# Attention's mix on TensorE: five of a block's ten tiles in the fifth pair, one in the first, four between the shift products of the fourth

**Trace summary.** One profiled execution on the slowest core, in us unless ns is written; L12 is line 12 of the kernel. 1 busy time (PEld: TensorE's weight loads), 2 busy tenths in 40 slices (PEclk: granted clock), 3 DMA queues, 4 the chain that ended last, 5 costly groups with the idle time before them and its releaser, 6 DMA issues.

```text
span 1844.3 us, 21682 instructions
## 1 busy us (share of the span) xinstructions
PE 1596.9 (87%) x8385; PEld 1334.4 (72%) x8385; DVE 835.8 (45%) x1262; ACT 452.6 (25%) x788; POOL 317.6 (17%) x321
## 2 busy tenths in 40 slices
PE   0886996665999999984599998999999989999994
PEld 0886885565878787863378887787888778888883
DVE  6785555454677777754522224433111143233322
ACT  3672111332233333313411112212001131121110
POOL 3000000006555565603510000001000010000000
PEclk9996997895799998986789999999999999999997
DMA  0235432335343434305522222422422252232321
GB/s 10 82 109 189 146 136 96 130 78 151 91 121 114 124 113 124 114 7 210 177 97 97 100 75 93 159 95 95 151 90 75 83 182 97 84 129 101 128 97 45
DMA packets 100476, 202.58 MB, mean 110 GB/s; under 512 B 24775, under 2 KB 58847, under 8 KB 100379
## 3 DMA queue, kind: packets, MB, share of 16 engines
q1 hardware_dynamic: 77274, 126.43, 20.8%
q0 software_dynamic: 23104, 74.83, 12.3%
HBM read 147.29 MB, written 53.92 MB: 109 GB/s over the span
## 4 chain that ended last, share of the span: by engine, by line
PE 43%; DVE 3%; DMA 3%; ACT 2%; DVEq 2%; issue 1%; POOL 0%; SPq 0%; POOLq 0%; ACTq 0%
PE layers_y_ps L1660 27%; PE layers_sum_ps L1624 14%; PE layers_turn_ps L1643 2%; ACT layers_w_hi L1707 1%; DMA layers_raw<-in_L_gnn_W_neigh 1%; DMA layers_raw<-in_L_gnn_W_self 1%; DVE layers_w_lo L1774 1%; DVE layers_y L710 1%; DVEq L1812 1%; ACT layers_plain L1740 1%; DVEq L1818 0%; DVE layers_ln_stats L704 0%; DMA layers_counts<-counts_d 0%; DVEq L705 0%; DVE layers_turned_lo L1782 0%
## 5 line engine op out<-in xcount | busy, mean ns | idle before, releaser
L1138 POOL DMA_INDIRECT attention_got<-xl_d,attention_src x200 | 214.2, 1071 | 527.5 <-DMA attention_src<-in_src_held 382.1
L1660 PE MATMUL layers_y_ps<-layers_w_hi,layers_turned_hi 128*128 128x512 f32 x840 | 270.6, 404 | 11.4 <-DVE layers_turned_lo L1782 11.4
L1817 DVE TENSOR_TENSOR layers_y<-layers_y_ps,layers_side 128x1024 f32<-128x1024 f32 x50 | 61.2, 1224 | 482.7 <-PE layers_y_ps L1660 480.7
L1660 PE MATMUL layers_y_ps<-layers_w_lo,layers_turned_hi 128*128 128x512 f32 x840 | 265.7, 398 | 0.0
L1660 PE MATMUL layers_y_ps<-layers_w_hi,layers_turned_lo 128*128 128x512 f32 x840 | 265.0, 397 | 0.0
L1624 PE MATMUL layers_sum_ps<-layers_parts_hi,layers_counts 128*128 128x512 f32 x600 | 190.7, 400 | 7.8 <-POOL layers_parts_lo L1571 5.9
L1660 PEld LDWEIGHTS layers_y_ps<-layers_w_hi,layers_turned_hi 128*128 128x128 f32 x840 | 160.6, 195 | 44.3 <-DVE layers_turned_lo L1782 12.9
L1660 PEld LDWEIGHTS layers_y_ps<-layers_w_lo,layers_turned_hi 128*128 128x128 f32 x840 | 162.5, 193 | 35.1
L1624 PE MATMUL layers_sum_ps<-layers_parts_lo,layers_counts 128*128 128x512 f32 x600 | 187.3, 394 | 0.0
L1660 PEld LDWEIGHTS layers_y_ps<-layers_w_hi,layers_turned_lo 128*128 128x128 f32 x840 | 162.0, 193 | 34.7
L1624 PEld LDWEIGHTS layers_sum_ps<-layers_parts_hi,layers_counts 128*128 128x128 f32 x600 | 112.4, 191 | 30.8 <-issue 6.6
(11 more groups left out here) (253 smaller groups left out, 2288.5 us busy)
## 6 DMA issues: line engine op xcount, KB each, us to landing
layers_counts<-counts_d SPq DMA_DIRECT2D x30, 640.0 KB, 3.8
attention_dst_wide<-in_dst_held SPq DMA_DIRECT2D x20, 640.0 KB, 4.3
layers_rest<-x_d SPq DMA_DIRECT2D x23, 512.0 KB, 3.7
self_d<-layers_y POOLq DMA_DIRECT2D x20, 512.0 KB, 2.9
layers_side<-self_d SPq DMA_DIRECT2D x20, 512.0 KB, 3.9
layers_x<-x_d SPq DMA_DIRECT2D x17, 512.0 KB, 4.9
layers_raw<-in_L_gnn_W_self POOLq DMA_DIRECT2D x16, 512.0 KB, 4.6
layers_raw<-in_L_gnn_W_neigh POOLq DMA_DIRECT2D x16, 512.0 KB, 4.7
```

The source lines that it names most:

```text
L1138: pool.indirect_dma_start(got[s][:, t, :], None, xl_d, bass.IndirectOffsetOnAxis(src[s][:, t:t + 1], 0))\
L1660: last = nc.tensor.matmul(y_ps[n % 2][:, a:a + HALF], rows_in[:, k, :], w[:, begin + k, a:a + HALF], start=(k == 0 and p == 0), stop=(k == ...
L1817: nc.vector.tensor_tensor(out, product, side[:, :], ALU.add).then_inc(y_ps_free, 1)
```

**Timings so far.**

| what | value |
|---|---|
| time, median of 3 runs (lowest to highest) | 1838.74 us (1834.69 to 1850.93) |
| the profiled execution: its time, its span | 1846.11 us, 1844.3 us |
| mean granted clock of TensorE, whole span | 0.92 |
| busy share of the whole span: TensorE, VectorE, ScalarE, GpSimd | 87%, 45%, 25%, 17% |
| mix matmuls: first start, last start | 470.4 us, 827.4 us |
| TensorE busy from 440 to 840 us | 376.14 of 400 us |
| granted clock from 440 to 470 us, from 470 to 480 us | 0.50, 0.80 |
| granted clock below 1.00 between 480 and 810 us, in steps of 10 us | 480: 0.88 and 490: 0.78; 520: 0.76 and 530: 0.90; 560: 0.66; 610: 0.86 and 620: 0.80; 650: 0.74 and 660: 0.92; 690: 0.66; 730: 0.66; 780: 0.73 and 790: 0.93 |
| mix matmuls' idle time before them that VectorE's weighing ended | 10.7 us in all |
| VectorE's weighing of five tiles | 1.47 us |

**Computes.**

```python
xl = (x @ Wl).reshape(n, H, D)                      # H = 4 heads, D = 64
xr = (x @ Wr).reshape(n, H, D)
msg = xl[src] + xr[dst]
act = jnp.where(msg > 0, msg, NEG_SLOPE * msg)
e = jnp.einsum('ehd,hd->eh', act, att)
m = jax.ops.segment_max(e, dst, num_segments=n)
p = jnp.exp(e - m[dst])
denom = jax.ops.segment_sum(p, dst, num_segments=n)
alpha = p / (denom[dst] + 1e-16)
out = jax.ops.segment_sum(alpha[..., None] * xl[src], dst, num_segments=n)
out = out.reshape(n, HID)
return out @ W_up
```

**Patch.**

`mix` takes a list of tiles and waits for the half of the weighing that a tile belongs to. The first five tiles of a block stay in the fifth pair of the next block. Of the other five, one stays in the first pair of the block after that; the other four go to its fourth pair, one behind each second shift product of the block between (10 products, a mix tile behind the second, fourth, sixth and eighth). A block's mix so ends three pairs later than before; `finish` and the store of a block come one block later. The last block's second half is mixed in one go, as before.

```diff
@@ -1036,6 +1036,7 @@
 
     PAIRS_HELD = SUB_TILES // 2
     LAST = SUBS * PAIRS_HELD
+    SHIFT_MIX = range(PAIRS_HELD + 1, SUB_TILES)
     rounds = nc.values_load(g["rounds"][0:1, 1:2], min_val=1, max_val=ROUNDS)
     with nc.Fori(0, rounds) as again, ExitStack() as ctx:
         m = Memory(nc, ctx, "attention")
@@ -1118,10 +1119,11 @@
             load(2)
             sp.wait_ge(nothing_made, 1)
             sp.dma_start(mixed_d[SUB * SUBS:ROWS, :], nothing[:, :]).then_inc(nothing_stored, 16)
-            for j in range(3, SUBS):
+            load(3)
+            for j in range(4, SUBS):
                 load(j)
-                store(j - 3)
-            for j in range(SUBS - 3, SUBS):
+                store(j - 4)
+            for j in range(SUBS - 4, SUBS):
                 store(j)
             sp.wait_ge(nothing_stored, 16)
             for s in range(2):
@@ -1190,27 +1192,30 @@
 
             def take_shift(j):
                 pe.wait_ge(shift_ready, j + 1)
+                late = iter(SHIFT_MIX)
                 for t in range(SUB_TILES):
                     nc.tensor.matmul(score_ps[j % 2][:, t, :], hot_t[j % 3][:, t * P:(t + 1) * P],
                                      shift[j % 2][:, :, :].rearrange("p k t -> p (k t)"), start=False, stop=False,
                                      skip_group_check=True)
+                    if t % 2 and j >= 1:
+                        mix(j - 1, [next(late)] if t < 2 * len(SHIFT_MIX) else [])
                 for t in range(2):
                     last = nc.tensor.matmul(score_ps[j % 2][0:SUB, SUB_TILES, t * KH:(t + 1) * KH],
                                             g["ident"][:, t * SUB:(t + 1) * SUB], fall[j % 2][:, :],
                                             start=False, stop=(t == 1), skip_group_check=True)
                 last.then_inc(shifted, 1)
 
-            def mix(j, half):
-                tiles = range(half * PAIRS_HELD, (half + 1) * PAIRS_HELD)
-                pe.wait_ge(weighed, 2 * j + half + 1)
-                if half == 0 and j >= 2:
-                    pe.wait_ge(out_ready, j - 1)
+            def mix(j, tiles):
                 for t in tiles:
+                    if t % PAIRS_HELD == 0:
+                        pe.wait_ge(weighed, 2 * j + t // PAIRS_HELD + 1)
+                    if t == 0 and j >= 2:
+                        pe.wait_ge(out_ready, j - 1)
                     last = nc.tensor.matmul(mix_ps[j % 2][:, :, :].rearrange("p h d -> p (h d)"), hot[j % 2][:, t, :],
                                             weighted[j % 2][:, t].rearrange("p h d -> p (h d)"), start=(t == 0),
                                             stop=(t == SUB_TILES - 1))
-                if half:
-                    last.then_inc(mixed_in, 1)
+                    if t == SUB_TILES - 1:
+                        last.then_inc(mixed_in, 1)
 
             for i in range(LAST + PAIRS_HELD + 2):
                 j, q = i // PAIRS_HELD, i % PAIRS_HELD
@@ -1221,9 +1226,11 @@
                 if 2 <= i < LAST + 2:
                     score(i - 2)
                 if q == 4 and 1 <= j <= SUBS:
-                    mix(j - 1, 0)
-                if q == 0 and j >= 2:
-                    mix(j - 2, 1)
+                    mix(j - 1, range(PAIRS_HELD))
+                if q == 0 and 2 <= j <= SUBS:
+                    mix(j - 2, [PAIRS_HELD])
+                if q == 0 and j == SUBS + 1:
+                    mix(j - 2, range(PAIRS_HELD, SUB_TILES))
 
         @block.scalar
         def _(act):
@@ -1381,7 +1388,11 @@
                     weigh(j - 1, 0)
                 if q == 4 and 1 <= j <= SUBS:
                     weigh(j - 1, 1)
-                if q == 1 and j >= 2:
+                if q == 1 and 3 <= j <= SUBS:
+                    finish(j - 3)
+                if q == 0 and j == SUBS + 1:
+                    finish(j - 3)
+                if q == 1 and j == SUBS + 1:
                     finish(j - 2)
 
 
```

**After the run.** Change in run time: +1.9%.

The changed kernel takes 1882.07 us (median of 10 runs, 1873.61 to 1887.82) against 1845.4 us for the kernel before (median of 10): a ratio of 1.0193, 95% interval 1.0162 to 1.0223. It is slower by about 37 us, where 1811 us was forecast, 28 us less than the 1838.74 us (median of 3) that was known of the kernel before.

A forecast was written before the change was run, and what follows sets the result against it. TensorE was taken as the attention stage's limit, busy 376 of 400 us. Falls gone (24 us) and shorter waits (4 to 7 us) gave 28 to 31 us, less about 1 us at the end: 1811 us, range 1800 to 1830.

The forecast's parts named there:

- TensorE's barest stretch is filled with wide matmuls; I expect the falls to go: Attention stage, short shift products: four mix tiles among them end the clock falls; eight blocks save 2.97 us each, 24 us.
- four tiles of 0.48 us each, moved with nothing added to TensorE's time: Mix tiles put among the shift products: no matmul removed, each tile priced at 0.48 us from 2.40 us for five.
- with TensorE's 1.9 us gone from the first pair, VectorE gets its work sooner, and about 0.2 us is left of the wait ahead of the fifth pair's mix: Fifth pair's mix: wait for VectorE's weighing falls from 1.04 to about 0.2 us; some nine blocks save 4 to 7 us.
- The way to the other side: Shift ends 1.9 us later, mix waits 1 us more in 20 blocks, falls stay: about 1859 us; slower by over 1%: 0.05.
- The later finish and store: End of the stage: one finish more stands behind the last mix, costing about 1 us.

**Why the prediction was wrong.**

The main cause: alternating four mix tiles with the shift products cost 33 us of the 37 us. With the same tiles in the same pair but in one run ahead of the products, the kernel took 1850.05 us, 1.0013 of the kernel before, against 1.0193 with the tiles between the products; 1.8% of 1845 us is 33 us. The other 4 us are not clear of noise (1.0013 has an interval of 0.9976 to 1.0050). Most of the 33 us came through TensorE's clock, and not in the profiled run alone: the mean granted clock of the whole span was 0.903 to 0.910 in 12 runs of the changed kernel, 0.912 to 0.926 in 10 with the tiles in one run, and 0.914 to 0.929 in 25 of the kernel before.

**The step that failed: "TensorE's barest stretch is filled with wide matmuls; I expect the falls to go".** They came oftener: the granted clock was at its lower level, 1.2 GHz, for 95.5 us between 480 and 800 us against 54.6 us before, in 12 falls against 8. The stretch from the first shift product to the next 512-column matmul, behind which the clock falls, grew from 1.4 us to 4.1 us, and a tile of the mix between products of 4 columns did not make it like a run of tiles: with the four tiles in one run ahead of the products there were 9 falls (61.4 us). The forecast took any wide matmul among the products for a filled stretch.

Two more runs show that what TensorE does in this stretch changes the falls. With a 512-column matmul added behind each of the four tiles the clock never fell between 480 and 817 us, and the kernel was 28 us faster than the changed one (1853.91 us), though TensorE had 76 matmuls more to do. With two such matmuls among the shift products of the kernel before, and no mix tile, the stretch was longer (1.9 us), the falls went from 8 to 13, and the kernel took 1869.78 us. In these runs a short bare stretch (1.4 us, 8 falls) was met by a fall less often than a longer one with some wide matmuls in it (1.9 us with two 512-column matmuls, 13 falls; 4.1 us with four mix tiles, 12 falls), and only the one with four of each kind had none. Why two 512-column matmuls or four mix tiles are too little stays open: four 512-column matmuls without the tiles were not run, and the length of a block, which changed with the stretch each time, was not varied by itself.

In the changed kernel TensorE is recorded as busy for 319.42 of 320 us while its granted clock is 0.85 of full speed. The Trainium skill, "TensorE: Matmul & The Clock Gate", section "What's actually happening", says that the clock gate is set by how busy the PE has been recently; the falls here came with no idle time on record (the 0.6 us that are idle lie in four blocks without a fall), so the record's busy time is not that measure. The Trainium skill, "Perfetto Trace Analysis", section "Identifying the Most-Contended Engine", calls the share of time that matmuls are busy no good measure of how close a kernel is to roofline, the chip's peak rate, and gives the pipelining of matmuls as the reason; this trace agrees on the measure, for another reason: 99.8% busy at a clock of 0.85.

**The term that was mis-sized: four tiles of 0.48 us each, moved with nothing added to TensorE's time.** In a run a tile takes 0.47 to 0.48 us; alternated with products it takes 0.58 to 0.59 us, and a tile with the two products behind it takes 0.89 us. Shift products and four tiles take 3.8 us interleaved and 3.1 us with the tiles in a run. A block without a fall and without its wait took 16.75 us of TensorE before (17.80 less 1.04, 17.40 less 0.65) and 17.68 us after (17.83 less 0.15): 0.93 us more, 0.6 us of it gone with the tiles in a run (17.08 us). That is 11 us in 19 blocks; the other 22 us of the 33 us are the clock's, by subtraction. The traces point the same way: between 480 and 800 us alone the lower level stood 34 us longer than with the tiles in a run (95.5 against 61.4 us), which at half speed is 17 us.

**The step that held: with TensorE's 1.9 us gone from the first pair, VectorE gets its work sooner, and about 0.2 us is left of the wait ahead of the fifth pair's mix.** The wait went from 0.64 to 1.04 us in blocks without a fall to 0.15 us; all idle time ahead of mix matmuls that the weighing ended went from 10.7 us to 2.4 us. But it was worth only 8 us. With the four tiles in one run the wait was as short (2.4 us in all) and the time was still that of the kernel before: nine falls stayed, and a block held 0.3 us more of TensorE (17.08 against 16.75 us), 6 us in 19 blocks.

**The way to the other side, falls as often as before and 1 us more of waiting in each block, for 1859 us,** had the clock in it and was too small: the falls came oftener than before, and the feared wait did not come (0.15 us). A shift that ends later cost no wait that these runs show.

**The later finish and store** were given 1 us, for a finish more at the end. Alone, in the kernel before, they made no difference: 1846.58 us, ratio 0.9998 (0.9977 to 1.0018).

**What to carry to other kernels.**

Where TensorE's clock falls though the engine is recorded as busy, look at the granted clock block by block and at what stands in the microseconds ahead of a fall, before a matmul is moved there. Keep wide matmuls of one kind in runs: alternating them with tiny ones cost 0.6 us a block here, and the clock fell 12 times instead of 9 in 320 us. Price a moved matmul by a row that shows it in its new neighbourhood, not by its share of a run.

**What was not expected of the hardware.**

More work made the kernel faster: 76 matmuls of 512 columns, 18 us by themselves, held TensorE at 2.4 GHz from 480 to 817 us and took 28 us off the time. The same kind of matmul, two a block and without mix tiles beside them, raised the time at the lower clock from 54.6 to 88.7 us of 320 us.
